# Moving one normalisation, one cast, the gathers and two stores in a fused language-model block

## The edit

In even steps the normalisation of chunk s + 3 moves from in front of the transpose of the probabilities to the place where VectorE waits for the output product. The cast of f = 3 moves from VectorE to ScalarE in blocks 0 to 5, and each rest from f = 3 to f = 7 moves one place back in VectorE's order. Embedding gathers are issued five chunks ahead instead of six, with the prefill six ahead. Two of the four last stores are issued by ScalarE.

```diff
@@ -215,11 +215,13 @@
 
         def cast_on_dve(m):
 
-            return 2 if m == LAST - 1 else ON_ACT
+            return 2 if m == LAST - 1 else ON_ACT if m == LAST else ON_ACT - 1
 
         def casts_ahead(m):
 
             return sum(cast_on_dve(i) for i in range(m))
+
+        out_v = out.rearrange("(c t p) e -> c p t e", t=T, p=P)
 
         block = ctx.enter_context(nc.Block())
 
@@ -270,8 +272,6 @@
                     rows32 = slice(32 * g, 32 * g + 32)
                     sp.dma_start(v_x[rows32, c % 2, :, g].rearrange("p t h x -> p t (h x)"),
                                  v_sb[rows32, c % 2].rearrange("p t h x -> p t (h x)")).then_inc(vx_landed[c % 2], 16)
-
-            out_v = out.rearrange("(c t p) e -> c p t e", t=T, p=P)
 
             def store(m, p):
                 c = 2 * m + p
@@ -297,8 +297,8 @@
                 if s == 0:
                     sp.dma_start(w12[:, 1, :], w2).then_inc(wff_landed[1], 16)
                     prefill(6)
-                if live(s + 7):
-                    prefill(s + 7)
+                if s >= 1 and live(s + 6):
+                    prefill(s + 6)
                 if s >= 3:
                     n2_turned(s - 1)
                 if BY_PE <= s + 3 < NC:
@@ -306,7 +306,7 @@
             n2_turned(NC - 1)
             for p in range(2):
                 store(LAST - 1, p)
-            for t in range(BT):
+            for t in range(0, BT, 2):
                 sp.wait_ge(y_ready, 2 * LAST + t + 1)
                 sp.dma_start(out_v[2 * LAST + t // T, :, t % T, :], y[:, t // T, t % T, :])\
                     .then_inc(y_stored[t // T], 16)
@@ -395,7 +395,6 @@
             add_down_bias(1)
             add_output_bias(4)
             deviation1(6)
-            gather(8)
             add_output_bias(5)
             for s in range(3, NC):
                 if s == 3:
@@ -405,8 +404,8 @@
                 if down_block(s - 1) is not None:
                     add_down(down_block(s - 1), 0)
                     add_down(down_block(s - 1), 1)
-                if live(s + 6):
-                    gather(s + 6)
+                if live(s + 5):
+                    gather(s + 5)
                 if s == 3:
                     add_down_bias(s - 1)
                 if live(s + 3):
@@ -722,10 +721,7 @@
                     residual(s - 1)
                     ternary(4)
                 elif n is not None:
-                    parts(n, 3)
                     normalise2(s - 1)
-                    if live(s + 3):
-                        normalise1(s + 3)
                 else:
                     normalise2(s - 1)
                 turn_probs(s)
@@ -735,15 +731,15 @@
                     low_part1(5)
                     ternary(5)
                 elif n is not None:
+                    parts(n, 3)
                     parts(n, 4)
-                    parts(n, 5)
                 else:
                     if live(s + 3):
                         normalise1(s + 3)
                 scale_context(s)
                 turn_context(s)
                 if n is not None:
-                    parts(n, 6)
+                    parts(n, 5)
                 elif s >= 4 and live(s + 4):
                     statistics1(s + 4)
                 elif s == 3:
@@ -757,10 +753,13 @@
                     low_part2(s - 1)
                     statistics1(s + 4)
                 elif n is not None:
+                    parts(n, 6)
+                    low_part2(s - 1)
                     parts(n, 7)
-                    low_part2(s - 1)
                     if live(s + 4):
                         statistics1(s + 4)
+                    if live(s + 3):
+                        normalise1(s + 3)
                 else:
                     if live(s + 4):
                         aggregate1(s + 4)
@@ -946,7 +945,7 @@
                     if live(s + 1):
                         queries(s + 1)
                     exponentials(s)
-                    for f in range(ON_ACT, FB):
+                    for f in range(cast_on_dve(n), FB):
                         high_part(n, f)
                     high_part2(s - 1)
                     if live(s + 1):
@@ -1004,6 +1003,11 @@
                 if f >= ON_ACT:
                     high_part(LAST, f)
 
+            for t in range(1, BT, 2):
+                act_e.wait_ge(y_ready, 2 * LAST + t + 1)
+                act_e.dma_start(out_v[2 * LAST + t // T, :, t % T, :], y[:, t // T, t % T, :])\
+                    .then_inc(y_stored[t // T], 16)
+
         @block.tensor
         def _(pe):
             def mm(o, l, r, start, stop):
```

## The program it belongs to

```python
h = take(W, x).moveaxis(0, -1) + b                 # x: 16 x 256 token ids
h = h + attention(layernorm(h), 16 heads of 16)    # S = 16, B = 256, E = 256
h = h + ffn(layernorm(h))
# ffn: gelu(n @ ternary(W1).T + b1) @ ternary(W2).T + b2, inner width 1024
```

## Where the time went without the edit

| what | value |
|---|---|
| median of 3 runs | 297.96 us (297.6 to 300.85) |
| the profiled execution: its time / its span | 298.64 us / 296.7 us |
| TensorE matmul, busy share of the span | 91% |
| VectorE, ScalarE, GpSimd | 82%, 74%, 48% |
| an even step and the odd one before it | 15.41 us, 15.35 us |

### Its profile

One profiled execution on the slowest core, in us unless ns is written; L12 is line 12 of the kernel. 1 busy time (PEld: TensorE's weight loads), 2 busy tenths in 40 slices (PEclk: granted clock), 3 DMA queues, 4 the chain that ended last, 5 costly groups with the idle time before them and its releaser, 6 DMA issues.

```text
span 296.7 us, 9232 instructions
## 1 busy us (share of the span) xinstructions
PE 268.9 (91%) x3750; PEld 199.7 (67%) x3750; DVE 242.0 (82%) x480; ACT 220.5 (74%) x378; POOL 142.8 (48%) x155
## 2 busy tenths in 40 slices
PE   8996869594996999999999999999999999977996
PEld 8975657373475875787478757885688568634755
DVE  2879878979899689997999789978997699769483
ACT  5544687977778489976998699859995999395290
POOL 2884866794756275747565665244422311132100
PEclk9999988897798999999999999999999999998999
DMA  7646997876696759895959697739473754263502
GB/s 259 135 72 139 240 249 164 145 128 126 118 139 105 144 85 211 132 203 77 194 147 149 144 183 139 146 71 164 127 134 68 124 130 82 48 107 108 110 35 71
DMA packets 52810, 39.69 MB, mean 134 GB/s; under 512 B 31520, under 2 KB 44192, under 8 KB 52512
## 3 DMA queue, kind: packets, MB, share of 16 engines
q0 software_dynamic: 10944, 15.73, 34.9%
q1 hardware_dynamic: 40960, 22.44, 31.7%
q10 hardware_dynamic: 864, 0.93, 0.9%
HBM read 16.28 MB, written 4.19 MB: 69 GB/s over the span
## 4 chain that ended last, share of the span: by engine, by line
PE 37%; DVE 27%; issue 12%; ACT 11%; DMA 6%; POOL 5%; SPq 1%; ACTq 0%; POOLq 0%; DVEq 0%
PE ps L1010 36%; DVE row_max L502 5%; POOL hid L322 4%; DVE shifted L506 3%; ACT k_x L848 3%; DVE prob_t L512 3%; DMA hid<-in_table,idx_sb 3%; DMA hid<-in_rows 3%; DVE w L609 3%; DVE w L613 2%; ACT L877 2%; DVE hid L461 2%; ACT act L877 2%; DVE stats L467 2%; DVE n L442 1%
## 5 line engine op out<-in xcount | busy, mean ns | idle before, releaser
L1010 PE MATMUL ps<-t,w 128*128 128x256 bf16 x512 | 62.8, 281 | 2.2 <-DVE w L613 2.1
L848 ACT ACTIVATE k_x<-ps,cols_sb,k_down 128x256 f32<-128x256 f32 x124 | 59.8, 570 | 2.3 <-PE ps L1010 2.3
L1010 PE MATMUL ps<-n_t,t 128*128 128x512 f16 x256 | 60.4, 386 | 0.1
L322 POOL DMA_INDIRECT hid<-in_table,idx_sb x32 | 52.8, 1651 | 15.2 <-issue 8.2
L1010 PEld LDWEIGHTS ps<-t,w 128*128 128x128 f16 x512 | 51.0, 101 | 11.1 <-DVE w L613 3.0
L877 ACT ACTIVATE act<-ps,cols_sb 128x512 f32<-128x512 f32 x64 | 40.7, 704 | 8.5 <-PE ps L1010 8.4
L613 DVE TENSOR_TENSOR w<-act,w 128x512 f16<-128x512 f32 x64 | 42.8, 681 | 2.5 <-ACT w L885 1.5
L1010 PEld LDWEIGHTS ps<-n_t,t 128*128 128x128 bf16 x256 | 24.6, 99 | 27.9 <-issue 2.3
L338 POOL TENSOR_SCALAR var<-mom 128x2 f32<-128x2 f32 x16 | 4.7, 292 | 79.9 <-DVE mom L473 79.9
L1010 PE MATMUL ps<-n_t,w_hi 128*128 128x256 f16 x256 | 38.5, 273 | 0.3 <-DVE n_t L449 0.3
L1010 PE MATMUL ps<-v_x,prob_t 128*32 128x68 f32 x1024 | 19.7, 229 | 16.6 <-DVE prob_t L512 14.0
(11 more groups left out here) (93 smaller groups left out, 491.8 us busy)
## 6 DMA issues: line engine op xcount, KB each, us to landing
v_x<-v_sb SPq DMA_DIRECT2D x64, 68.0 KB
hid<-in_rows SPq DMA_DIRECT2D x16, 256.0 KB, 4.8
hid<-bo_all POOLq DMA_DIRECT2D x16, 256.0 KB, 6.3
hid<-in_rows POOLq DMA_DIRECT2D x16, 256.0 KB, 4.3
hid<-y POOLq DMA_DIRECT2D x12, 256.0 KB, 6.4
out<-hid SPq DMA_DIRECT2D x12, 256.0 KB, 3.1
w<-in_w SPq DMA_DIRECT2D x2, 1024.0 KB, 7.5
n_t<-n_parts SPq DMA_TRANSPOSE x52, 2.7
```

The source lines that it names most:

```text
L322: nc.gpsimd.indirect_dma_start(hid[:, tile(c, t)], None, table, bass.IndirectOffsetOnAxis(ap=idx_sb[:, c * T + t:c * T + t + 1], axis=0), ...
L848: last = nc.scalar.activation(k_x[:, c % 2, g, h, :], ps[:, BANK_K, g * CT:(g + 1) * CT], ACT.Identity, bias=cols_sb[:, col:col + 1], scal ...
L1010: return nc.tensor.matmul(o, l, r, start=start, stop=stop)
```

## Forecast, written ahead of the run

The prediction took TensorE to bound the kernel where the change acts. A 1.8 us stall less the 0.42 us gap, +1.4 us in each of six even steps, gave +8.4 us and 306.2 us, range 302.5 to 308.5.

## Timing with the edit

Run time went up by 2.3%.

| kernel | median | executions | ratio to before (95% interval) |
|---|---|---|---|
| before | 298.16 us | 297.60 to 300.85 us (4) | 1 |
| after | 309.44 us | 304.29 to 312.88 us (4) | 1.023 (1.012 to 1.034) |

The ratio leaves out two executions of the kernel after, 311.76 and 312.88 us, whose mean granted clock was 0.961; the two that it rests on took 304.29 and 307.11 us at 0.983.

The account below looks back on a forecast made before the run.

Parts of the forecast that it names:

- The stall on f = 5: Even steps, seventh of 32 down matmuls: TensorE, its matmuls in order, waits about 1.8 us for the rest of f = 5.
- TensorE as the bound: Even step from 180.65 us: matmuls busy 14.99 of 15.41 us; only the 0.42 us idle before the attention contexts is reachable.
- The net: Per even step: +1.8 - 0.42 = +1.4 us; for the six even steps from 4 to 14, +8.4 us.
- The slack of the extra cast, the late normalisation and the later gathers: The extra cast on ScalarE, the later gathers and the later normalisation were said to have slack; no size given.
- The last stores on two queues: Last stores: issued in 0.58 us each, about as fast as their tiles arrive, so two queues give about 0.
- The strongest way to the other side: Even steps: another limit absorbs the stall, only the 0.42 us gap in six steps counts, giving 295.5 us; no separate chance.

## Review

### Why the prediction held in the main, and where it did not

The main cause of the loss is the place of one VectorE operation: the rest of slice f = 5 (its `act_lo`, which the seventh of 32 down matmuls reads) behind the context's transpose. TensorE stands still for it for 1.75 to 2.36 us in each of the six even steps from 4 to 14. With that rest put back and all else of the change kept, the kernel took 295.7 us instead of 309.4; with that rest moved alone, nothing else, the kernel before went from 299.3 to 310.9 us, and 9.6 us of that stand in the five even steps from 6 to 14.

- The stall on f = 5, forecast at about 1.8 us: shown. TensorE broke off after exactly six down matmuls. The hole was 1.75 to 1.85 us in four even steps, 2.26 and 2.36 us in the other two and, with the rest moved alone, 1.75 us.
- TensorE as the bound, with only the 0.42 us ahead of the contexts to win in each of six even steps: right for steps 6 to 12 of the kernel before, which have this gap. Step 14 has none. Step 4 has one of 2.50 us and, behind it, 32 matmuls that took 5.33 us instead of 3.67 at the lower clock; in the kernel after the gap was 1.50 us and the clock stayed at its upper level. So step 4 became 0.86 us shorter, where the sum made it 1.4 us longer. That the shorter gap kept the clock up is not shown: with the rest moved alone the gap was 2.50 us and the clock did not fall there either.
- The net, forecast at 1.4 us per even step: too small for the five from 6 to 14, which grew by 8.88 us in all, 1.78 on average. Steps 8 and 12 grew by 1.52 and 1.44 us, about as forecast; step 14, with no gap to win, by 1.93; steps 6 and 10 by 1.96 and 2.03. In these two the reciprocal started 0.56 and 0.65 us after the contexts' end by the profile, in the other three 0.06 to 0.14 us after it, and in the kernel before 0.04 us (step 10). The sum took VectorE's slot over from before and had no term for such a delay.
- The slack of the extra cast, the late normalisation and the later gathers: shown only in sum, since the kernel that keeps them all and puts the rest back is not slower than the one before (0.988 of its time). The reciprocal's delay speaks against full slack. In steps 6, 8 and 10 of the kernel after, and of the kernel with the rest put back, GpSimd's second gather began 0.10 to 0.16 us ahead of the contexts' end, and there the reciprocal was 0.14 to 0.65 us late; before, that gather began 0.44 us behind the contexts' end (steps 6 and 8) or there was none, and the delay was 0.04 to 0.05 us. With the later gathers alone it began behind the contexts' end, too, without such a delay. No run moves the gathers alone within the new order, so that they are the cause is not shown.
- The last stores on two queues brought nothing, as forecast: 2.2 us from the last tile to the end in both kernels.
- The time: 306.2 us was forecast within 302.5 to 308.5. The two executions with a mean granted clock of 0.983 took 304.3 and 307.1 us; the median of all four is 309.4 us and lies above the range. Where that clock was 0.983, the kernel after averaged 305.7 us (two executions) and the kernel before, in another series, 296.6 us (297.83, 296.58, 295.96 and 296.16): 9.1 us apart, against a forecast of 8.4. That the size fits so well is in part luck: in the profiled executions the six even steps differ by 8.0 us, because five grew by more than forecast and step 4 went the other way. The lead-in, for which the sum had no term, is as large as half the effect: step 4 began between 83.9 and 88.5 us in the profiles of the five kernels here.

The strongest way to the other side in the forecast, that something else absorbs the stall so that only the gap counts (295.5 us), is almost what the kernel with the rest put back measured, 295.7 us. That is a coincidence of the number: there the stall was removed, not absorbed, and in the profiled execution 2.06 us of the gain came from step 4 and only 0.45 us from the five even steps behind it. Two of these won the gap (15.02 us instead of 15.41 and 15.44), two others had a late reciprocal (15.75 and 15.35 us), and step 14 had no gap to win (15.02 after 14.94 us).

The hole repeats in every even step. The Trainium skill, page "Perfetto Trace Analysis", section "Optimization Strategy", says that the same gap repeating on the engine that should be saturated can mean that there is too little SBUF or PSUM for the next tile. Here the gap meant something else: it went away without any buffer added, by moving one operation ahead of three others on VectorE.

### What to carry to other kernels

Work that is taken out from in front of a critical operation fills a slot behind it and pushes what stood there back, so check each of the moved operations for the first matmul that waits for it, not only the ones named in the change. A slot between two dependent operations of the same engine (here between the transpose of the probabilities and the contexts' end) is worth as much as a gap on the bottleneck: it had room for three rests, 1.85 us, and the change filled it with two. When such a move wins 0.4 us in front and loses 2 us behind, undo the part behind first. And look at every repetition before multiplying by their number: the first and the last even step here had other gaps than the four between.

### What was not expected of the hardware

In the lead-in from 30 to 83 us, where every kernel here runs nearly the same instructions, the granted clock differed between executions from 0.81 to 0.94, and the start of step 4 by 4.6 us, though two kernels with the same clock as the earliest from 60 to 83 us (0.93) began it 1.8 and 2.7 us later. And the reciprocal started 0.56 or 0.65 us behind the contexts' end in two of five even steps of the kernel after, but 0.06 to 0.14 us behind it in the other three, with the same 64 matmuls ahead of it. Of these five steps the three in which a gather of GpSimd had begun just ahead of the contexts' end are the three with more than 0.08 us (0.14, 0.56 and 0.65); the cause stays open.
